# An attention and expert kernel whose first batch is prepared ahead of the main loop, with one transfer per split part

### What does this kernel compute?

```python
h = _layernorm(x) * (1 + ca) + sa
Q, K, V = heads(h @ Wq.T + bq), heads(h @ Wk.T + bk), heads(h @ Wv.T + bv)
scores = einsum('bhqd,bhkd->bhqk', Q, K) * scale
pos_key, pos_query = rel_emb @ Wpk.T + bpk, rel_emb @ Wpq.T + bpq       # 128 positions, per head
c2p = take_along_axis(einsum('bhqd,shd->bhqs', Q, pos_key) * scale, rel_pos)
p2c = take_along_axis(einsum('bhkd,shd->bhks', K, pos_query) * scale, p2c_pos)
probs = softmax(scores + c2p + swapaxes(p2c))
x = x + ga * (einsum('bhqk,bhkd->bhqd', probs, V) @ Wo.T + bo)
h = _layernorm(x) * (1 + cb) + sb
# 8 experts of hidden size 352, two of them for each row, and one shared expert
x = x + gb * (shared(h) + sum_over_top2(weight * expert(h)))
```

### What was edited?

Batch 0 is taken out of the slots. Its preparation is written ahead of the loop, in straight code:

- Its rows load first. The constants are loaded in the order in which they are needed and counted on semaphores of their own, two of them through the ScalarE queue. Seven constants that are needed only later load after the tables.
- VectorE takes the statistics of batch 0 alone, then normalizes its rows. The statistics of batches 1 to 3 are taken right ahead of the loop, and those of batches 4 to 7 in slots -4 to -1, with a second pair of ScalarE activations at slot 0.
- VectorE splits q and k of batch 0, one at a time, and the ScalarE queue writes each part as it is done. GpSimd still splits the end rows, and it splits q and k of batches 1 to 7 as before.
- q, k, ends and D of batch 0 use four PSUM banks in place of one.
- GpSimd sets the zeros and ones that VectorE set. The fixed rows of q_rows and k_rows are written in three pieces each. The zeros of the skewed buffer go to DRAM through the ScalarE queue.
- PARTS has a new order, so that the rows of one part lie at equal steps. For every batch one transfer with a repeated source writes all rows of a part: 6 transfers in place of 12. The tables go out in 6 transfers and come back in 2, in place of 3 and 12.

```diff
-PARTS = (0, 0), (0, 1), (1, 0), (1, 1), (0, 2), (2, 0)
+PARTS = (2, 0), (1, 0), (0, 0), (0, 1), (0, 2), (1, 1)
+ROWS_OF_PART = ((2, 1, 3), (1, 4, 2), (0, 1, 1)), ((0, 1, 3), (3, 2, 2), (4, 1, 1))
...
+EARLY_BANK = {"q": PT_BANK + 1, "k": PV_BANK, "ends": RAW, "D": S_BANK}
+
+
+def aux_bank(name, n):
+    return EARLY_BANK.get(name, AUX) if n == 0 else AUX
...
-        LOADS = 22
+        LOADS = 7
...
-        N_PARTS = 2 * NP + 6
+        N_PARTS = 6 + 6
...
+        def rows_of_part(dst, k, i):
+            j, step, count = ROWS_OF_PART[k][i]
+            return dst[:, j:j + step * (count - 1) + 1:step, :], count
+
+        def write_parts(eng, k, i):
+            dst, count = rows_of_part(parts_dram[k].rearrange("h (d j) t -> (h d) j t", j=NP), k, i)
+            return eng.dma_start(dst, part[i][:, k, :].unsqueeze(1).to_broadcast([P, count, T])).then_inc(parts_out, 16)
+
+        def write_ends(eng, i, k):
+            dst = bass.AP(ends_dram.tensor, (i * 2 + k) * 2 * H * T, [[P, NB], [T, 2 * H], [1, P]])
+            return eng.dma_start(dst, e_part[i][:, k, :]).then_inc(parts_out, 16)
...
+            sp.dma_start(x_in, x[0].rearrange("(n p) c -> p n c", p=P)).then_inc(x_in_ld, 16)
+            for dst, src in ((rel_sb[:, 0, :], rel), (w_pos[:, 0, :], wpk), (cols_sb[:, :], cols),
+                             (rel_sb[:, 1, :], rel_rev), (w_pos[:, 1, :], wpq)):
+                sp.dma_start(dst, src).then_inc(pos_in, 16)
+            for dst, src in ((id_sb[:, :], ident), (w_in[:, 0, :], wq), (w_in[:, 1, :], wk), (w_in[:, 2, :], wv)):
+                sp.dma_start(dst, src).then_inc(qkv_in, 16)
+            for dst, src in ((own_sb[:, :], own_head), (fixed_sb[:, :], fixed), (mask_sb[:, :], skew_mask),
+                             (bv_sb[:, :], bv.partition_broadcast(P))):
+                sp.dma_start(dst, src).then_inc(own_in, 16)
+            for b in range(1, B):
+                if b == 4:
+                    for i in range(3):
+                        sp.wait_ge(tab_parts, i + 1)
+                        for k in range(2):
+                            dst, count = rows_of_part(tab_dram[k], 1 - k, i)
+                            sp.dma_start(dst, tab_part[i][:, k, :].unsqueeze(1).to_broadcast([P, count, P])).then_inc(tab_out, 16)
+                sp.dma_start(x_all[:, b * NB:(b + 1) * NB, :], x[b].rearrange("(n p) c -> p n c", p=P)).then_inc(xall_in, 16)
+            sp.wait_ge(tab_out, 16 * 6)
+            for k in range(2):
+                sp.dma_start(tables[k][:, :, :], tab_dram[k].rearrange("(h d) j s -> (d j) h s", d=D)).then_inc(tab_in, 16)
+            sp.wait_ge(e_parts, 1)
+            for i in range(3):
+                write_ends(sp, i, 0)
+            for dst, src in ((w_in[:, 3, :], wo), (gw_sb[:, :], gate_w), (index_sb[:, :], index.partition_broadcast(P)),
+                             (tri_sb[:, :, :], tri_ones), (dest_sb[:, :, :, :], dest),
...
                 if u >= NW:
                     sp.wait_ge(scored, 4 * (u - NW) + 4)
                     sp.wait_ge(s_ps, 4 * (u - NW) + 4)
+                else:
+                    sp.wait_ge(zero_set, 2)
...
                 for k in range(2):
-                    for j, pair in enumerate(PARTS):
-                        dst = bass.AP(parts_dram.tensor, (k * H * QK_ROWS + j) * T, [[NP * T, P], [1, T]])
-                        sp.dma_start(dst, part[pair[k]][:, k, :]).then_inc(parts_out, 16)
+                    for i in range(3):
+                        write_parts(sp, k, i)
...
                     for k in range(2):
-                        dst = bass.AP(ends_dram.tensor, (i * 2 + k) * 2 * H * T, [[P, NB], [T, 2 * H], [1, P]])
-                        sp.dma_start(dst, e_part[i][:, k, :]).then_inc(parts_out, 16)
+                        write_ends(sp, i, k)
...
                     sp.wait_ge(s_ps, 16 * (g - RING) + 16)
+                else:
+                    sp.wait_ge(q_fixed, g + 1)
+                    sp.wait_ge(k_fixed, 2 * g + 2)
...
+                if u == 0:
+                    sp.wait_ge(modr_done, 1)
+                    sp.dma_start(rows_dram, mod_rows).then_inc(modr_out, 16)
...
-            pe.wait_ge(loads, 16 * LOADS)
+            pe.wait_ge(pos_in, 16 * 5)
+            mm(ps[:, 1, 0:P], w_pos[:, 0, :], rel_sb[:, 0, :])
+            mm(ps[:, 2, 0:P], w_pos[:, 1, :], rel_sb[:, 1, :]).then_inc(setup_pe, 1)
+            pe.wait_ge(mod_w_in, 16 * 2)
             pe.wait_ge(setup_act, 1)
             for i in range(6):
                 last = mm(ps[:, 0, i * B:(i + 1) * B], wm_sb[:, i, :], mod_in[:, :])
             last.then_inc(setup_pe, 1)
-            mm(ps[:, 1, 0:P], w_pos[:, 0, :], rel_sb[:, 0, :])
-            mm(ps[:, 2, 0:P], w_pos[:, 1, :], rel_sb[:, 1, :]).then_inc(setup_pe, 1)
-            pe.wait_ge(mods_done, 1)
-            pe.transpose(ps[0:B * 8, 3, 0:P], mods[:, :, :].rearrange("p b i -> p (b i)"), id_sb[:, :]).then_inc(setup_pe, 1)
-            pe.wait_ge(modr_done, 1)
+            pe.wait_ge(qkv_in, 16 * 4)
...
-                pe.wait_ge(aux_read, AUXN[name, arg])
-                return ps[:, AUX, :]
+                if aux_bank(name, arg) == AUX:
+                    pe.wait_ge(aux_read, AUXN[name, arg])
+                return ps[:, aux_bank(name, arg), :]
...
+            h_cols(0)
+            project(0, 0)
+            project(0, 1)
+            end_rows(0)
+            step_cols(0)
+            values(0)
+            pe.wait_ge(mods_done, 1)
+            pe.transpose(ps[0:B * 8, 3, 0:P], mods[:, :, :].rearrange("p b i -> p (b i)"), id_sb[:, :]).then_inc(setup_pe, 1)
+            pe.wait_ge(modr_done, 1)
+            pe.wait_ge(loads, 16 * LOADS)
             for u in range(-H, NH + 3):
                 slot(u)
             last = B - 1
...
-            act.wait_ge(loads, 16 * LOADS)
+            act.dma_start(c_sb[:, :], c).then_inc(mod_w_in, 16)
+            act.dma_start(wm_sb.rearrange("p i n -> p (i n)"), wmod).then_inc(mod_w_in, 16)
...
-                act.activation(k_rows[:, :, seg, :], fixed_sb[:, col:col + 1].unsqueeze(2).to_broadcast([ROWS, RING * QG, KW]),
-                               ACT.Copy).then_inc(rows_fixed, 1)
-            act.wait_ge(ln1_stats, B)
-            act.activation(rstd_all[:, :], mv_all[:, :, 1], ACT.Ln, bias=eps_sb[:, 0:1]).then_inc(ln1_rstd, 1)
-            act.wait_ge(ln1_rstd, 1)
-            act.activation(rstd_all[:, :], rstd_all[:, :], ACT.Exp, scale=-0.5).then_inc(ln1_rstd, 1)
+
+            def ln1(i0, i1, step):
+                act.activation(rstd_all[:, i0:i1], mv_all[:, i0:i1, 1], ACT.Ln, bias=eps_sb[:, 0:1]).then_inc(ln1_rstd, 1)
+                act.wait_ge(ln1_rstd, 2 * step + 1)
+                act.activation(rstd_all[:, i0:i1], rstd_all[:, i0:i1], ACT.Exp, scale=-0.5).then_inc(ln1_rstd, 1)
+
+            def fix_k_rows(g, seg):
+                col = fixed_sb[:, 2 - seg:3 - seg].unsqueeze(2).to_broadcast([ROWS, QG, KW])
+                act.activation(k_rows[:, QG * g:QG * (g + 1), seg, :], col, ACT.Copy).then_inc(k_fixed, 1)
+
+            act.wait_ge(ln1_stats, 1)
+            ln1(0, NB, 0)
+            act.wait_ge(zero_set, 1)
+            for s in range(SK):
+                gaps = bass.AP(skew_dram, s * 8 * P * WIN, [[WIN, P], [P * WIN, 8], [1, P]])
+                act.dma_start(gaps, winc[:, 0:8 * P].rearrange("p (n w) -> p n w", n=8)).then_inc(gaps_zeroed, 16)
+            act.dma_start(bass.AP(skew_dram, SK * 8 * P * WIN, [[1, P]]), winc[0:1, 0:P]).then_inc(gaps_zeroed, 16)
+            act.wait_ge(own_in, 16 * 4)
+            fix_k_rows(0, 0)
+            fix_k_rows(0, 1)
+            for i in range(3):
+                act.wait_ge(first_parts, i + 1)
+                write_parts(act, 0, i)
+            for i in range(2):
+                act.wait_ge(first_parts, 4 + i)
+                write_parts(act, 1, i)
+            act.wait_ge(qk_parts, 1)
+            write_parts(act, 1, 2)
+            act.wait_ge(e_parts, 1)
+            for i in range(3):
+                write_ends(act, i, 1)
+            for g in range(1, RING):
+                for seg in range(2):
+                    fix_k_rows(g, seg)
...
             for u in range(-H, NH + 3):
+                if u == 0:
+                    act.wait_ge(ln1_stats, B)
+                    ln1(NB, B * NB, 1)
                 slot(u)
...
+            pool.memset(winc[:, 0:8 * P], 0.0).then_inc(zero_set, 1)
+            for v in v_sb:
+                last = pool.memset(v[:, :, :], 1.0)
+            last.then_inc(ones_set, 1)
+            pool.memset(winp[:, :, :, :], 0.0)
+            pool.memset(winc[:, 8 * P:NW * WSLOT], 0.0).then_inc(zero_set, 1)
...
-            pool.wait_ge(loads, 16 * LOADS)
+            pool.wait_ge(own_in, 16 * 4)
...
-                pool.wait_ge(tab_out, 48)
-                if n > 0:
-                    pool.wait_ge(parts_out, 16 * N_PARTS * n)
+                pool.wait_ge(parts_out, 16 * N_PARTS * n)
...
-                if h == 3 and n < B:
```

(158 more changed lines are left out.)

30 lines of the change are left out of this document (5 added, 25 removed).

### Where does the old version spend its time?

How to read it: one execution, slowest core, us unless ns; L and a number is a source line. 1 busy time by engine, 2 the same in 40 slices (tenths; PEclk the granted TensorE clock), 3 DMA queues, 4 the chain that set the end, 5 groups by cost and what they waited for, 6 DMA issues and landing times.

```text
span 1256.3 us, 25077 instructions
## 1 busy us (share of the span) xinstructions
PE 1093.5 (87%) x8215; PEld 789.1 (63%) x8215; DVE 746.4 (59%) x2089; ACT 735.7 (59%) x1304; POOL 614.0 (49%) x587
## 2 busy tenths in 40 slices
PE   1329999989999899999989989989999998999980
PEld 1217666766666566666666666766766556999970
DVE  7317656756666666766576676657666363333335
ACT  3007767776777667767776776776888422333330
POOL 0455525653863665376457627654451320444444
PEclk9999999998999999999999999999999999999995
DMA  7179999998999988998999999999995432666646
GB/s 193 49 189 310 264 311 297 255 287 245 276 263 298 295 236 261 316 291 241 295 292 276 249 320 296 257 280 256 327 281 171 118 109 89 209 201 209 198 143 205
DMA packets 372588, 303.21 MB, mean 241 GB/s; under 512 B 26877, under 2 KB 360766, under 8 KB 372318
## 3 DMA queue, kind: packets, MB, share of 16 engines
q1 hardware_dynamic: 367918, 292.24, 81.3%
q0 software_dynamic: 4544, 9.38, 2.0%
HBM read 202.82 MB, written 100.73 MB: 242 GB/s over the span
## 4 chain that ended last, share of the span: by engine, by line
PE 61%; DVE 11%; DMA 8%; issue 7%; SPq 5%; POOL 5%; ACT 3%; DVEq 0%; POOLq 0%
PE ps L485 38%; PE ps L586 12%; PE ps L488 8%; DMA winp<-skewed 5%; POOL expert_rows L978 3%; DVE score L1133 2%; POOL x_pair L925 1%; DVE stage L1122 1%; SPq L362 1%; DMA pT<-expert_rows 1%; ACT pT L805 1%; ACT score L811 1%; SPq L367 1%; SPq L308 1%; PE ps L751 1%
## 5 line engine op out<-in xcount | busy, mean ns | idle before, releaser
L933 POOL TENSOR_TENSOR mask_t<-mask_sb,D_sb 128x512 f32<-128x512 f32 x256 | 265.5, 1048 | 356.8 <-DVE stage L1122 356.7
L1133 DVE CUSTOM_DVE_ANT_0 score<-ps,winc 128x512 f32<-128x512 f32 x512 | 332.6, 686 | 123.9 <-PE ps L488 118.3
L805 ACT ACTIVATE pT<-ps 128x512 f32<-128x512 f32 x512 | 278.7, 595 | 211.7 <-PE ps L586 205.1
L811 ACT ACTIVATE score<-score,low 128x512 f32<-128x512 f32 x512 | 341.6, 721 | 68.7 <-DVE low L1133 68.1
L586 PE MATMUL ps<-id_sb,score 128*128 128x128 f32 x2048 | 280.6, 281 | 9.8 <-ACT pT L805 9.8
L586 PEld LDWEIGHTS ps<-id_sb,score 128*128 128x128 f32 x2048 | 231.0, 144 | 21.0 <-issue 10.4
L488 PE MATMUL ps<-id_sb,winp 128*128 128x128 f32 (+1 forms) x1024 | 235.4, 288 | 0.0
L1122 DVE TENSOR_TENSOR stage<-ps,mask_t 128x512 f32<-128x512 f32 x256 | 176.0, 687 | 97.8 <-PE ps L485 80.2
L485 PE MATMUL ps<-k_rows,q_rows 73*128 73x320 bf16 (+3 forms) x1024 | 202.1, 279 | 17.5 <-DMA winp<-skewed 16.6
L488 PEld LDWEIGHTS ps<-id_sb,winp 128*128 128x128 f32 (+1 forms) x1024 | 137.3, 142 | 70.5 <-issue 29.3
L485 PE MATMUL ps<-pT 128*128 128x128 f32 (+1 forms) x940 | 160.9, 328 | 0.8 <-ACT pT L903 0.8
(11 more groups left out here) (191 smaller groups left out, 986.9 us busy)
## 6 DMA issues: line engine op xcount, KB each, us to landing
skewed<-stage SPq DMA_DIRECT2D x256, 256.0 KB, 4.1
winc<-skewed SPq DMA_DIRECT2D x128, 512.0 KB, 5.2
winp<-skewed SPq DMA_DIRECT2D x128, 512.0 KB, 6.4
pT<-in_w_cat SPq DMA_DIRECT2D x39, 576.0 KB, 4.0
parts<-part SPq DMA_DIRECT2D x96, 128.0 KB
k_rows<-parts SPq DMA_DIRECT2D x64, 168.0 KB
q_rows<-parts SPq DMA_DIRECT2D x32, 192.0 KB
pT<-expert_rows SPq DMA_DIRECT2D x39, 130.0 KB, 2.2
```

Source lines behind the costliest of these rows:

```text
L805: act.activation(pT[:, u % NPT, :, i * P:(i + 1) * P], ps[:, PT_BANK + o % 2, :].rearrange("p (n q) -> p n q", n=NB), ACT.Copy).then_inc(p ...
L811: act.activation(score[:, o % NS, :], score[:, o % NS, :], ACT.Exp, scale=-1.0, bias=low[:, o % NS:o % NS + 1]).then_inc(exps, 1)
L933: pool.tensor_tensor(mask_t[:, 2 * (u % 2) + k, :, :], mask_sb[:, :].unsqueeze(1).to_broadcast([P, NB, P]), D_sb[:, n % 2, k, :, h].unsque ...
L1133: dve.tensor_tensor_reduce(score[:, o % NS, :], ps[:, S_BANK + o % 3, :], winc[:, w0:w0 + T], -1.0, 3.0e38, ALU.add, ALU.min, low[:, o % N ...
```

### How fast was the old version?

| | |
|---|---|
| time, median of three executions | 1275.58 us (1271.33 to 1282.6) |
| the profiled execution: time | 1258.06 us |
| the profiled execution: span | 1256.3 us |
| granted TensorE clock, mean | 0.972 |
| busy share of the span: TensorE, its weight loads, VectorE, ScalarE, GpSimd | 87%, 63%, 59%, 59%, 49% |
| DMA, mean over the span | 241 GB/s |
| chain that ended last, by engine | PE 61%, DVE 11%, DMA 8%, issue 7%, SPq 5%, POOL 5%, ACT 3% |
| lines of SPq in that chain | L362 1%, L367 1%, L308 1% |

### Faster or slower?

Run time went down by 3.7%.

| | before | after |
|---|---|---|
| time, median of four executions each | 1273.45 us (1259.28 to 1282.6) | 1218.95 us (1214.32 to 1224.25) |
| ratio | | 0.9625, 95% interval 0.9573 to 0.9676 |
| the profiled execution: time / span | 1258.06 / 1256.3 us | 1220.55 / 1218.7 us |
| granted TensorE clock, mean | 0.972 | 0.947 |
| first scores of slot 0 | 92.59 us | 57.80 us |

The change is faster by 3.75%, 48 us by the ratio (41 to 54 by its interval). The two profiled executions differ by only 37.6 us.

A forecast was written before the change was run, and what follows sets the result against it. The prediction took the start ahead of slot 0 as one serial chain bound by waits, and the loop as busy on TensorE (94%) and DMA engines (97%): 1275.6 - 33 (start) - 4 (merged writes) = about 1238 us, range 1220 to 1257.

The forecast's parts named there:

- Step 1: Ahead of slot 0: one serial, wait-bound chain; its work comes earlier, net 38 - 5 = 33 us earlier at slot 0.
- up to the start of the split: Start, normalization: with batch 0's inputs loaded first, it is normalized near 13 us, about 29 us earlier.
- from the split to the loads of the stacked rows: Start: old path 21.4 us; VectorE splitting in halves, parts written at once, about 12, giving 9 more.
- from there to the first scores: Start: old path of 20.3 us kept; given back 3 us for statistics between skewed writes, perhaps 2 for competing transfers.
- Step 2: Start, split to stacked-row loads: about 12 us in place of 21.4, 9 us gained.
- Step 3: Loop: part issue shrinks from 6.47 to perhaps 3.5 us in seven batches; one or two blocks on the chain, 4 us.
- The rival named in the forecast: Loop: starts earlier but loses the lead as larger transfers delay skewed rows, about 1285 us; chance of slower 0.02.

### Why the forecast held in direction and at the start, and where its terms were off

**The outcome.** The kernel went from 1273.45 to 1218.95 us, ratio 0.9625 (0.9573 to 0.9676). Forecast were 1238 us, as 33 us from the start and 4 us from the merged writes, and a range of 1220 to 1257. The measured median lies 1 us under that range; relative to the time before, -2.9% was forecast and -3.75% measured, which on the forecast's base of 1275.6 us is 1228 us, 10 under the forecast. Two causes make up the gain, and each was run alone on one chip. With the new start and the old part writes in the loop the kernel was 2.9% faster, 37 us (26 to 47 by the interval; the medians, 1271.9 and 1246.4, differ by 25.5). With the merged part writes and the old start it was 1.8% faster, 23 us (16 to 30; medians 1271.9 and 1250.3). On that chip a kernel with both, in which ten late transfers stood behind the first stack, was 4.4% faster, 55 us, so the two add up within their intervals. On a second chip the changed kernel gained only 2.5%, 31 us (21 to 42).

**Step 1, the start is one serial chain and its work comes earlier: right in sum, 33 us forecast, 34.8 traced.** The first scores moved from 92.59 to 57.80 us. Its pieces:

| piece | forecast | traced |
|---|---|---|
| up to the start of the split | 29 us earlier | 33.5 (50.89 to 17.42) |
| from the split to the loads of the stacked rows | 9 shorter | 4.0 shorter (21.4 to 17.4) |
| from there to the first scores | 5 longer | 2.7 longer (20.3 to 23.0) |

The 29 us were forecast for the normalization, and that began 28.5 us earlier (39.70 to 11.20). The other 5 us of the first row lie between it and the split, and no term of the forecast held them: VectorE normalizes in 1.11 us where GpSimd took 3.12, and q and k now have a PSUM bank each, whose share was not measured by itself. These 5 us made up for the 5 us that were missing in the second row, so that the stacked rows loaded 37.5 us earlier against a forecast 38. That the sum came out so well is in part luck. The largest single part is that batch 0 no longer waits for the other rows and their statistics: with the rows of all batches loaded first and all eight statistics taken ahead of the normalization again, it began at 27.84 us in place of 11.20, the first scores came 18.1 us later and the kernel took 1248.1 us, against 1220.1 on the same chip for a kernel with batch 0's own statistics first.

**Step 2, the split and the writing of parts take 12 us: missed, 17.4.** I had counted the split and the writes, and left out what stands between them and the stacked rows in the SyncE queue. GpSimd ends the end rows only at 27.4 us, then the queue issues three end writes and ten transfers of constants and padding. They issue from 29.73 to 34.68 us, and the stacked rows follow at 34.82. These rows are from the timeline of the changed kernel:

```profile
26.72 0.63 POOL L1013 TENSOR_TENSOR e_part<-e_f,one_sb 128x256 bf16<-128x256 f32 x1
...
29.73 0.69 SPq L346 DMA_DIRECT2D w_in<-in_wo  x1
...
34.01 0.67 SPq L349 DMA_DIRECT2D expert_rows<-in_pads  x1
```

With these ten behind the first stack, the stack was issued 2.1 us earlier and the scores came 2.0 us earlier, so the queue's order is only 2 of the 5 us.

**Step 3, the merged writes give 4 us: missed by the most, 23 by the ratio and 21.6 by the medians.** I priced them as issue time, 3 us less in each of seven batches with one or two of these on the chain. The queue did not get that time: alone, the merging shortened the block of parts and ends by 0.5 us per batch. At the start it did bring the first scores 2.4 us earlier (92.59 to 90.19). What I left out is TensorE's clock. Behind each batch's part writes TensorE waits inside slot 11 for the skewed loads. With the new start and single-row writes these waits were 2.0 to 3.0 us in five of six batches, and in three of them the whole of slot 12 ran at half clock: it took 10.2 us in place of 5.7, and slot 13 10.2 to 12.0 in place of 8.2. With the new start and merged writes they were 0.7 to 2.8 us in the same five batches, and one slot 12 fell for most of its length (9.5 us). With the old start the kernel before had two such slots and the merged writes none.

In the profiled loops with the new start TensorE was at half clock for 85 us with single-row writes and for 57 with merged ones, and the loops were 896.4 and 878.5 us long. Eight transposes took 1.71 us at half clock and 0.87 at full, so half a us for each of the 29 us is at most 14 of the 17.9 us, an estimate. With the old start the loops were 878.9 and 865.3 us long, with 38 and 27 us at half clock: by the same estimate 5 of the 13.6 us. The kernel before was profiled in one of its shortest executions.

Every execution lists span and mean granted clock, and the clock is either full or half, so the half-clock time is twice (1 - clock) times the span. Over the 28 executions of the kernel before beside these experiments, on two chips, span rises by 0.46 to 0.48 us per us of it, with correlations of 0.96 and 0.99. The two chips' lines are 1.4 us apart at 80 us of it. The extremes are 1241.4 us at a clock of 0.982 and 1280.8 us at 0.946. Most of the spread of the kernel before goes with this time. So does the difference of the two chips: the median half-clock time was 112 us on one and 83 on the other, where the kernel before was 11.8 us shorter and the change gained less. With merged writes alone it was 72 us, against the 112 us of the kernel before on the same chip. 40 us times 0.47 is 19 us; at an equal 80 us the merged kernel is 5 us shorter (1250.6 against 1255.6). The sum, 24 us, stands for the measured 21.6.

By the two traces the direct part is larger: the spans are 1256.3 and 1238.0 us with 71 and 59 us at half clock, so 6 of the 18.3 us would come with the clock and 12 would not. So the direct part of the merged writes' gain is an estimated 5 to 12 us, and the rest comes with the clock. In kernels with the new start the mean clock of an execution says less, as three of their traces have 36 to 39 us of half clock ahead of the first scores, where it costs almost nothing: over the twelve executions with small extra transfers the correlation is 0.32.

The slope is of executions that differ by chance, so the split is worked out and not isolated by an experiment; the half clock and the long slots themselves are in the rows. The Trainium skill, "TensorE: Matmul & The Clock Gate", Part 1, says that the array runs at either 1.2 or 2.4 GHz by how busy it has been recently; the trace agrees, with eight transposes at 1.71 and 0.87 us.

**The rival named in the forecast**, a loop that loses the lead to a worse phase and ends near 1285 us, came true in part, but small. In the traces the loop behind the new start is 17.5 us longer with single-row writes (896.4 against 878.9) and 13.2 us longer with merged ones (878.5 against 865.3), with 48 and 29 us more at half clock. But both traces with the old start are of executions shorter than the median of their kernel. By the medians on one chip the new start, 34 to 35 us ahead at the first scores, gained 25.5 us with single-row writes and 30.2 with merged ones (1250.3 to 1220.1, the kernel with ten late transfers moved and first scores at 55.84); by the ratio it gained 37 with single-row writes. How much of the lead the loop loses is therefore somewhere from nothing to 9 us.

**The merged writes and the queue.** Seven extra transfers of 64 bytes per batch behind the merged writes cost 21 us (1225.7 to 1246.7 us on one chip), so issue time on the SyncE queue does reach the end. But merging alone shortened the block of parts and ends by only 0.5 us (9.95 to 9.46 us, means over seven batches): the parts took 2.0 us less, and the end writes behind them 1.5 more. What it did change is how the DMA engines are filled: in the 5 us behind ten from the first part write they moved 227 GB/s in the kernel before and 258 with merged writes alone, and with the new start 223 and 256 (means over seven batches). Whether that fuller stretch, or the 0.5 us, is what keeps the waits of slot 11 short enough was not isolated and stays open.

### What carries over to other kernels?

Take the serial start from the trace, and price what stands between its last result and the transfer that needs it in the same in-order queue. When TensorE is near 94% busy, a late load costs more than its wait: look at the granted clock of the stretch behind it, since waits of 2.4 to 3.0 us here were followed, in three of six batches of one trace, by another 6 to 8 us lost at half clock. And one profile can be a lucky execution; before a loop is called unchanged on a pair of traces, put their clocks beside the medians.

### What did the runs show of the hardware?

VectorE's tiny operations on the modulation columns took 0.17 us alone and 0.97 us while GpSimd built its masks (27.31 to 31.37 us). The kernel after:

```profile
26.70 0.17 DVE L1376 TENSOR_SCALAR mod_t<-mod_t 128x8 f32<-128x8 f32 x1
...
27.31 4.06 POOL L1006 TENSOR_TENSOR mask_t<-mask_sb,D_sb 128x512 f32<-128x512 f32 x4
...
28.41 0.97 DVE L1379 TENSOR_TENSOR mods<-mod_t 128x8 f32<-128x8 f32 x1
29.42 0.97 DVE L1375 TENSOR_SCALAR mod_t<-mods 128x8 f32<-128x8 f32 x1
...
31.63 0.17 DVE L1378 TENSOR_SCALAR mod_t<-mod_t 128x8 f32<-128x8 f32 x1
```

A copy of two columns took 1.40 us beside GpSimd's fill of zeros and ended as that did:

```profile
5.40 4.21 POOL L982 MEMSET winc<- 128x4928 f32 x1
...
8.23 1.40 DVE L1118 COPY mod_t<-pT 128x2 f32<-128x2 f32 x1
```

The four beside the masks took about as long as one mask each (1.05 us), and the copy ended with the fill. The Trainium skill, "SBUF — State Buffer", "Who interferes with whom", says that VectorE and GpSimd share a pair of ports which one instruction holds to its end; the trace agrees with these numbers. The copy lies on the chain of the start, the others lie ahead of the statistics that ended at 40.6 us.

In the start of the kernel after, the half clock cost next to nothing. The kernel with small extra transfers has the same start and was profiled at full clock there (a window of it, then of the kernel after: length, busy time of the five engines' rows, granted clock, DMA share and GB/s):

```profile
20.00:68.60 48.60, 21.38 (x122) 15.32 (x115) 34.88 (x105) 14.27 (x16) 21.94 (x23) 1.00 0.90 245
20.00:68.60 48.60, 20.27 (x111) 14.45 (x107) 34.76 (x105) 14.29 (x16) 21.95 (x23) 0.51 0.91 245
```

The first scores came at 57.80 us in both, and the first softmax activation of slot 8 at 111.11 us at full clock and 111.42 at half: 0.3 us for 48 us at half clock, where in slot 12 of the loop the same clock cost 4.5 of 10.2 us.
